# Eight-core transformer block: the second pair's weight split moved behind the first key's rotation on VectorE

**Profiler page.** How to read it: one execution, slowest core, us unless ns; L and a number is a source line. 1 busy time by engine, 2 the same in 40 slices (tenths; PEclk the granted TensorE clock), 3 DMA queues, 4 the chain that set the end, 5 groups by cost and what they waited for, 6 DMA issues and landing times. The chain is left out here.

```text
span 205.4 us, 6053 instructions; the slowest of 8 cores (202.4 to 205.4 us)
## 1 busy us (share of the span) xinstructions
PE 171.8 (84%) x2399; PEld 122.7 (60%) x2399; DVE 161.9 (79%) x301; ACT 134.3 (65%) x213; POOL 99.9 (49%) x106
## 2 busy tenths in 40 slices
PE   2996889797896996998989989955976999899674
PEld 2631347484583673775767867934954667576463
DVE  3689978999999999998998986563288848967431
ACT  2215189799696896997989977217535456344572
POOL 0245987795996987799859300026040100202320
PEclk9999589999999999999999999999699679999999
DMA  5999423233323242342331300000000000000001
GB/s 131 220 332 264 110 60 96 54 92 81 86 60 90 61 99 64 80 105 64 69 77 31 79 3 0 3 0 13 3 0 0 3 2 0 3 3 0 3 0 51
DMA packets 11722, 12.80 MB, mean 62 GB/s; under 512 B 3056, under 2 KB 8848, under 8 KB 11568
## 3 DMA queue, kind: packets, MB, share of 16 engines
q1 hardware_dynamic: 11552, 12.17, 23.1%
q10 hardware_dynamic: 144, 0.26, 0.4%
HBM read 4.82 MB, written 0.26 MB: 25 GB/s over the span
## 5 line engine op out<-in xcount | busy, mean ns | idle before, releaser
L942 DVE TENSOR_TENSOR ah_pt_lo<-m_banks,ah_pt_hi 128x1024 f16<-128x1024 f32 x32 | 39.0, 1217 | 4.0 <-ACT ah_pt_hi L741 3.9
L934 DVE TENSOR_REDUCE ah_neg_max<-m_banks 128x2 bf16<-128x1024 f32 x32 | 38.8, 1213 | 1.1 <-PE m_banks L592 1.0
L733 ACT ACTIVATE m_banks<-m_banks 128x1024 f32<-128x1024 f32 x32 | 32.6, 1019 | 4.9 <-PE m_banks L553 4.5
L741 ACT ACTIVATE ah_pt_hi<-m_banks 128x1024 f16<-128x1024 f32 x32 | 32.8, 1024 | 0.9
L619 PE MATMUL m_banks<-ah_v_hi,ah_pt_hi 128*128 128x65 f16 x256 | 26.6, 195 | 0.4 <-DVE ah_heads_out L951 0.3
L619 PEld LDWEIGHTS m_banks<-ah_v_hi,ah_pt_hi 128*128 128x128 f16 x256 | 23.1, 97 | 6.0 <-issue 6.0
L620 PE MATMUL m_banks<-ah_v_lo,ah_pt_hi 128*128 128x64 f16 x256 | 26.4, 192 | 0.0
L621 PE MATMUL m_banks<-ah_v_hi,ah_pt_lo 128*128 128x65 f16 x256 | 26.3, 193 | 0.0
L578 PE MATMUL m_banks<-ah_cross 128*128 128x128 f16 x256 | 20.2, 223 | 4.0 <-DMA ah_cross<-ah_rot_lo 4.0
L620 PEld LDWEIGHTS m_banks<-ah_v_lo,ah_pt_hi 128*128 128x128 f16 x256 | 23.4, 98 | 0.1
L621 PEld LDWEIGHTS m_banks<-ah_v_hi,ah_pt_lo 128*128 128x128 f16 x256 | 23.4, 97 | 0.0
(11 more groups left out here) (224 smaller groups left out, 429.6 us busy)
## 6 DMA issues: line engine op xcount, KB each, us to landing
ah_sin_part<-ah_qk_full SPq DMA_DIRECT2D x48, 64.0 KB, 2.1
ah_cross<-ah_rot_hi SPq DMA_DIRECT2D x32, 64.0 KB, 2.0
ah_cross<-ah_rot_lo SPq DMA_DIRECT2D x32, 64.0 KB, 2.0
p_w_raw<-in_w_a SPq DMA_DIRECT2D x1, 1152.0 KB, 11.0
aw_cos<-in_cos SPq DMA_DIRECT2D x2, 256.0 KB, 5.1
aw_sin<-in_sin SPq DMA_DIRECT2D x2, 256.0 KB, 5.7
aw_wo<-in_wo_a SPq DMA_DIRECT2D x1, 512.0 KB, 10.1
p_w_raw<-in_w_a SPq DMA_DIRECT2D x2, 192.0 KB, 5.7
```

What stands on the lines that cost most here:

```text
L733: act.activation(turned[:, u % 2, :, :, :], turned[:, u % 2, :, :, :], ACT.Exp).then_inc(exp_ready, 1)
L741: act.activation(pt_hi[:, u, :, :, :], turned[:, u % 2, :, :, :], ACT.Copy).then_inc(pt_hi_ready, 1)
L934: dve.tensor_reduce(neg_max[:, u, :], scores[:], AX.X, ALU.max, negate=True).then_inc(max_ready, 1)
L942: dve.tensor_tensor(pt_lo[:, u, :, :, :], turned[:, u % 2, :, :, :], pt_hi[:, u, :, :, :], ALU.subtract).then_inc(pt_split, 1)
```

**Old kernel.**

| what | us |
|---|---|
| median of 3 runs | 207.45 (207.27 to 208.31) |
| span of the profiled execution, slowest core (5) | 205.4 |
| spans of the 8 cores | 202.4 to 205.4 |
| PE busy | 171.8 (84%) |
| DVE busy | 161.9 (79%) |
| ACT busy | 134.3 (65%) |
| POOL busy | 99.9 (49%) |

**Reference program.**

```python
x = x + attn_a(layernorm(x))      # 16 heads of 64, rotary + Fourier terms, x is (8, 512, 128)
x = x + ffn(layernorm(x))
x = x + attn_b(layernorm(x))      # chunked attention, 16 heads of 8
x = x + ffn(layernorm(x))

# attn_a, the part around the change
q, k, v = split(x @ w_qkv.T)
q = q * cos + rotate_half(q) * sin + fenc
k = k * cos + rotate_half(k) * sin + fenc
out = softmax(q @ k.T * scale) @ v
return out @ w_out.T + b_out
```

**Change tried.** VectorE's list ahead of the loop over pairs is put in another order. No instruction is added or removed.

```diff
             prep.dve_four(dve)
             times_both(at(0), 0, "q")
-            prep.dve_weights(dve, 1)
             times_both(at(0), 1, "k")
             add_rotation(dve, 1, at(0))
+            prep.dve_weights(dve, 1)
             times_both(at(1), 0, "q")
             maxima(at(0), 0)
             times_both(at(1), 1, "k")
```

**Estimate beforehand.** VectorE was taken to set TensorE's pace at the front: split 3.4 us later, less 1.27 us slack, let through whole as 2.2 us, gives 209.6; allowing for a possible clock fall, 209.8 us, range 208.4 to 211.2.

**Outcome.** Slower: a run takes 1.4% more time than it did.

The changed kernel took 210.91 us (median of 20 runs, 209.42 to 215.02); the kernel before, run beside it, 208.25 us (20 runs, 205.94 to 210.78). The ratio is 1.0135, 95% interval 1.011 to 1.016: slower by 1.35%, about 2.7 us. The medians are over all executions; the ratios and intervals compare only those in the faster of the two states in which this eight-core program is found. The prediction was 209.8 us in a range of 208.4 to 211.2.

What follows compares the result with a forecast made beforehand.

Steps and rivals of the forecast that it cites:

- The split ends near 17.9 us: Second pair's weight split on VectorE, now last: given up to 1.4 us, ending near 17.9, 3.4 us later.
- VectorE sets TensorE's pace here: Front of the attention: TensorE projects the second pair only after VectorE's split, ending at 14.48 us; first product at 14.58.
- Slack of 1.27 us before the first score: TensorE's wait after the second pair's projections for the first key's rotation, 17.67 to 18.94 us, taken off the delay.
- The projections take 3.1 us, and up to 2.6 more if the clock falls: Second pair's projections on TensorE: 3.1 us, up to 2.6 us longer if idling lowers the clock to 0.50.
- The first score 2.2 us late: First score on TensorE near 21.1 us: split 3.4 us later less 1.27 us of slack.
- Past that I let it through whole: After the first score VectorE is busy nearly all the time, so the 2.2 us delay reaches the end: 209.6 us.
- The 1.8 us that were to come back: Some 1.8 us of the projections' low-clock loss returns later, because the old first steps also ran at that clock.
- The key's gain buys nothing because both projections stand ahead of the first score: First key rotated near 16.5 instead of 18.07 us, useless as TensorE projects the second pair before the first score.
- The way to no slowdown: Earlier gap moves the low clock; first scores and pairs run at full clock: about 207.9 us; chance within 0.5% 0.12.

**Why the time came out as forecast, and which step of the forecast failed.**

The main cause of the slowdown is the one forecast: TensorE may project the second pair only when VectorE has split that pair's weights, and that split now ends 4.3 us later (17.79 against 13.48 us, means of 8 cores in one profile of each kernel). VectorE's first product came 0.44 us later in the second of these profiles, which is not of the change; counted from it the split ends 3.87 us later. With VectorE's new order kept and the wait for the split alone taken away (the low half of those weights zero, the split written aside), the kernel took 208.08 us, 0.9988 of the time before (0.9945 to 1.0031), against 1.0135 (1.011 to 1.016) for the change as made.

Step by step:

- "The split ends near 17.9 us": 17.79 on the mean core. The lateness was put at 3.4 us from one core, where the old split was stretched by GpSimd to 1.42 us and ended at 14.48. On six of the other seven it took 0.55 or 0.56 us and ended at 12.5 to 13.6. There it did not hold TensorE at all: the second pair's first product started 0.66 to 0.92 us behind it, right after the first pair's value projection. So the reading that VectorE sets TensorE's pace here held on two cores of eight in the kernel before; after the change it holds on all eight, where that product starts 0.10 us behind the split. The mean first projection is 3.75 us late (14.14 to 17.89), and counted from VectorE's first product 3.31 us, close to the 3.4 forecast.
- "Slack of 1.27 us before the first score": right for the page's core and one other, 0.61 to 0.87 us on six. The mean is 0.83.
- "The projections take 3.1 us, and up to 2.6 more if the clock falls": they took 3.09 us on two cores and 4.4 to 4.7 on six, 1.3 to 1.6 more and not 2.6, since the clock was back before their end. On those six the granted clock was 0.50 for part of them after TensorE had stood still for 3.78 to 4.04 us. The mean is 4.20. The Trainium skill, "TensorE: Matmul & The Clock Gate", section "What's actually happening", says that TensorE runs at 1.2 GHz when it has been idle and at 2.4 GHz when it has been kept busy; six cores agree, and so do all eight with the gap filled by products, where they kept 1.00; the two others of the changed kernel stood still a little less long (3.47 and 3.07 us on cores 5 and 7) and kept 1.00.
- "The first score 2.2 us late": on the page's core 5 it was 2.28 us (18.94 to 21.22), at full clock. On the mean core it was 3.96 us: 3.75 later start, 1.11 for the clock, less 0.90 of wait no longer needed; counted from VectorE's first product 3.52 us (3.31 + 1.11 - 0.90). The term that was too small is the clock's: 1.11 us at this point, where the forecast of the time added 0.2 for it.
- "Past that I let it through whole": this step failed. Of 3.96 us at the first score 1.75 were left at the first exponential (1.31 of 3.52, counted from VectorE's first product). The 1.8 us that were to come back were put down to the low clock of the old first steps. The traces give that at most 0.36 us: from the third split to the first exponential 4.17 us passed before on average, 3.80 to 3.82 on the four cores where it was shortest, among them core 7, which kept the full clock, and core 1, which did not. The rest is GpSimd. While VectorE waits at the late projections and first score, GpSimd works off its backlog, and VectorE's third and fourth splits then run free of it or get in front of its key additions: 0.55 us for the fourth instead of 1.56 (3.81 down to 2.79 us on that stretch), and 4.20 down to 3.37 us from the first score to the end of the third split. No run took this contention away by itself, so its part is read from traces, not shown by an experiment.
- "The key's gain buys nothing because both projections stand ahead of the first score": the gain is small to begin with: the split that went out of the key's way had taken only 0.55 or 0.56 us on six cores, not 1.42, and one of the key's two additions still meets a GpSimd addition on every core (1.63 or 1.69 us). Counted from VectorE's first product the key is ready 0.79 us earlier (5.25 against 6.04), not 1.6. And the order is not the whole reason: with the first score put ahead of the projections the score came 4.3 us earlier, and the four runs still took 209.56 to 213.16 us (median 210.51), with the first exponential no earlier (28.57 against 28.18 us), as the next steps wait for the projections themselves.
- The way to no slowdown, a low clock moved out of the first steps and 1.8 of the 2.2 us given back: the low clock did move. From 24 to 30 us the changed kernel had 1.00 on all eight cores, where the kernel before fell to 0.50 on seven of them somewhere between 20 and 30 us. But it gave back at most those 0.36 us. Nor is the low clock the main loss where it went: with TensorE's gap filled by products, at full clock through all projections, the kernel still took 1.010 (1.006 to 1.014) of the time before.

So the cause was forecast, and the closeness of the number, 209.8 against 210.91 us, is in part luck: the low clock's 1.1 us in the projections was nearly left out, about 1.8 us that by the traces the order of VectorE and GpSimd gave back were not thought of, and the two work against each other. Against the kernel before as run beside it (208.25) the change costs 2.7 us, where 2.35 were forecast against 207.45. The mean core of the one profile shows 1.7 us of it; over all compared executions with recorded spans the mean core lost 2.2 us (203.8 to 206.0) and the slowest 2.6 us (206.1 to 208.7). So a single profile of each kernel gives the order of events, and its sizes only to about half a microsecond.

**What to carry to other kernels.**

Before an operation is moved behind another in one engine's list, find which other engine waits for it and how much slack lies between that wait and the next one that ends last: here a split could go 1.0 us later for no measurable loss and 3.9 us later for 1.35% (both counted from VectorE's first product). Read such slack from all cores, not from the page's: one stretched operation on one core gave 1.27 us where the mean was 0.83. A delay at the front also shifts which engine comes first where VectorE and GpSimd take turns, and that can give back more than the low clock takes in the delayed work: here, by the traces, about 1.8 us against 1.1.

**What was not expected of the hardware.**

- The same split of 128x384 elements took 0.55 us when it started 0.15 us before a GpSimd operation and up to 1.56 us when it started behind one (0.12 us behind: 1.56; 0.45 behind: 1.51). On the mean core this gave back more (about 1.8 us over two splits) than the fallen clock cost in the projections (1.1 us).
- The clock did not do the same on all cores of one execution: six fell after standing still for 3.78 to 4.04 us, and two, at 3.47 and 3.07 us, did not. The kernel before showed 0.50 on core 5 from 20.6 us on, after a stretch in which TensorE had worked for 1.15 of 2.60 us; the same core of the changed kernel, with 3.47 us of idle time just before, showed 1.00 throughout 18 to 24 us. And the length of the standstill does not decide it alone: with the first score put ahead of the projections TensorE stood still for 3.38 or 3.39 us, did the score's two products, and the clock fell to 0.50 within the projections on all eight cores.
